# The latent keys of the second layer projected one unit earlier, and their squares one unit earlier

## The edit

TensorE's projection of the latent keys moves from step 1 of a batch to step 0, and VectorE's copy, squares, sum and scaling of them from step 2 to step 1. The separate wait for the copied input at step 0 goes, since `latent` begins with the same wait. No operation is added or taken away.

```diff
@@ SecondPrepare.tensor
                 if step == 0:
-                    pe.wait_ge(self.y_copied, c + 1)
-                if step == 1:
                     self.latent(pe, c)
                 if step == 5:
                     self.turn_kv(pe, c)
@@ SecondPrepare.vector
-                if step == 2:
+                if step == 1:
                     self.squares(dve, c)
                 if step == 5:
                     self.scale_kv(dve, c)
```

## The computation

```python
x = x + 0.5 * _L1_ffn_ref(_layernorm(x), ...)          # linear layer
# attention of the second layer, on y = _layernorm(x)
kv_c = y @ W_kv                                          # latent keys, 32 wide
kv_c = kv_c * rsqrt(mean(kv_c * kv_c, -1) + EPS) * g_kv
q_c = y @ W_q
k_content, v = heads(kv_c @ W_kdec), heads(kv_c @ W_vdec)
q_content = heads(q_c @ W_qdec)
k_rope, q_rope = rotate(heads(y @ W_krope)), rotate(heads(q_c @ W_qrope))
```

## Where the time went without the edit

| | |
|---|---|
| median of 3 runs | 2123.01 us (2120.31 to 2126.08) |
| profiled execution: its time, its span | 2120.07 us, 2118.0 us |
| granted TensorE clock, mean of the span | 0.93 |
| busy shares of the span | TensorE 87%, VectorE 74%, ScalarE 63%, GpSimd 9% |
| rotary units of the first, second, third batch start on VectorE at | 1216.27, 1271.99, 1327.23 us |

### One profiled run, no edit

How to read it: one execution, slowest core, us unless ns; L and a number is a source line. 1 busy time by engine, 2 the same in 40 slices (tenths; PEclk the granted TensorE clock), 3 DMA queues, 4 the chain that set the end, 5 groups by cost and what they waited for, 6 DMA issues and landing times. The chain is left out here.

```text
span 2118.0 us, 31875 instructions
## 1 busy us (share of the span) xinstructions
PE 1840.3 (87%) x11023; PEld 800.0 (38%) x11023; DVE 1568.5 (74%) x2703; ACT 1329.8 (63%) x2731; POOL 186.9 (9%) x426
## 2 busy tenths in 40 slices
PE   2676789999999999979666499997999999999995
PEld 1454312222222222236455344432444444444453
DVE  6997699999999999943498577675666666666652
ACT  2443638888888888866354267763666565665652
POOL 3002610000000000010000100001000000000010
PEclk9777969999999999999878699997999999999996
DMA  2000510011011011000000136642333434343301
GB/s 53 1 1 30 140 38 23 22 30 37 22 30 37 22 31 36 7 16 1 1 0 0 38 105 209 223 160 81 103 107 110 126 106 126 95 116 109 110 11 53
DMA packets 61510, 135.86 MB, mean 64 GB/s; under 512 B 15149, under 2 KB 27782, under 8 KB 53658
## 3 DMA queue, kind: packets, MB, share of 16 engines
q1 hardware_dynamic: 54534, 130.89, 20.8%
q10 hardware_dynamic: 6816, 2.95, 0.6%
HBM read 88.42 MB, written 45.38 MB: 63 GB/s over the span
## 5 line engine op out<-in xcount | busy, mean ns | idle before, releaser
L1944 ACT ACTIVATE p_probs<-banks 128x512 f32<-128x512 f32 (+3 forms) x1792 | 876.0, 553 | 336.9 <-PE banks L1833 326.5
L1895 DVE TENSOR_REDUCE p_rowmax<-banks 128x1 f32<-128x1024 f32 x512 | 603.2, 1220 | 45.8 <-PE banks L1809 31.2
L1899 DVE CUSTOM_DVE_ANT_0 p_masked_scores<-banks,p_unmasked 128x896 f32<-128x896 f32 (+7 forms) x512 | 381.0, 757 | 214.5 <-issue 186.9
L1851 PE MATMUL banks<-p_probs,p_v 128*32 128x512 f32 (+3 forms) x3584 | 433.9, 560 | 5.9 <-ACT p_outs L1910 5.2
L1833 PE MATMUL banks<-second_q,second_k 120*128 120x512 bf16 (+7 forms) x1056 | 248.7, 330 | 4.3 <-ACT p_probs L1944 4.1
L1833 PE MATMUL banks<-first_q,first_k 51*128 51x512 bf16 x704 | 236.3, 384 | 5.5 <-ACT p_probs L1944 4.0
L1809 PE MATMUL banks<-first_k,first_q 48*128 48x512 bf16 x704 | 219.6, 401 | 14.0 <-PEq L838 8.6
L1833 PE MATMUL banks<-p_q,p_k 51*128 51x512 bf16 (+8 forms) x800 | 221.1, 348 | 0.2 <-ACT p_probs L1944 0.2
L1809 PE MATMUL banks<-second_k,second_q 120*128 120x512 bf16 (+3 forms) x528 | 148.5, 340 | 14.9 <-DVE p_maxes L1899 10.0
L1809 PE MATMUL banks<-p_k,p_q 48*128 48x512 bf16 (+4 forms) x560 | 158.9, 357 | 1.6 <-DVE p_maxes L1899 1.2
L1833 PEld LDWEIGHTS banks<-first_q,first_k 51*128 51x128 bf16 x704 | 64.8, 94 | 217.7 <-ACT p_probs L1944 169.1
(11 more groups left out here) (218 smaller groups left out, 2234.2 us busy)
## 6 DMA issues: line engine op xcount, KB each, us to landing
second_q<-second_q_parts SPq DMA_DIRECT2D x66, 320.0 KB
second_k<-second_k_parts SPq DMA_DIRECT2D x66, 320.0 KB
second_k_parts<-p_parts SPq DMA_DIRECT2D x16, 768.0 KB, 3.6
second_q_parts<-p_parts SPq DMA_DIRECT2D x16, 768.0 KB, 3.5
p_q<-second_q_parts SPq DMA_DIRECT2D x30, 320.0 KB
p_k<-second_k_parts SPq DMA_DIRECT2D x30, 320.0 KB
attention_out<-p_outs SPq DMA_DIRECT2D x256, 18.0 KB
first_k_parts<-p_parts SPq DMA_DIRECT2D x16, 192.0 KB, 3.2
```

The costliest lines, as they stand in the source:

```text
L1851: last = nc.tensor.matmul(big[32 * j:32 * j + 32, OUT, c0:BANK], vs[g % SLOTS][:, kt, j, :], probs[:, n % PROBS, j, c0:BANK], start=(kt == ...
L1895: nc.vector.tensor_reduce(rowmax[:, x, at:at + 1], src[:, 0:w], AX.X, ALU.max, negate=True).then_inc(found, FOUND)
L1899: nc.vector.tensor_tensor_reduce(masked_scores[:, find_no(i, n) % FIND_SLOTS, 0:w], src[:, 0:w], unmasked[:, S - w:S], 1.0, NEG, ALU.add, ...
L1944: nc.scalar.activation(probs[:, n % PROBS, heads[u % HG], c0:BANK], big[:, score_bank(slot), c0:BANK], ACT.Exp, scale=scale).then_inc(exp_ ...
```

## Forecast, written ahead of the run

The prediction took the chain of hand-overs between TensorE, VectorE and ScalarE at each batch's head as the bound. Three batches at 1.55 us plus 1.1 us for the first make 5.8 us; forecast 2128.5 us, range 2122 to 2133.

## Measured

The edit hardly moved the run time (+0.34%).

| | before | changed |
|---|---|---|
| median of 7 runs each | 2121.95 us | 2130.29 us (2126.24 to 2136.80) |
| ratio to before, 95% interval | | 1.0034 (1.0022 to 1.0047) |
| profiled execution: its time, its span | 2120.07 us, 2118.0 us | 2126.24 us, 2124.1 us |
| the stage: first copy of its input to the attention's first matmul | 225.75 us | 233.29 us |
| first batch: from that copy to unit 4's rotation | 12.89 us | 15.81 us |

What follows compares the result with a forecast made beforehand.

Steps and rivals of the forecast that it cites:

- The sum of delays: Head of the four batches: three at 1.55 us and the first at an estimated 1.1 us make 5.8 us.
- The delay of unit 1 by 1.55 us in each later batch: VectorE: unit 0's later rotation, then the squares, make unit 1's rotation end near 1279.75 instead of 1278.19, 1.55 us later.
- That the projection of unit 1 keeps its place: TensorE: moving the 1.87 us latents ahead of unit 0 leaves the sum of work before unit 1's projection unchanged.
- That the squares cost nothing where they stood: VectorE, before the change: the squares ran ahead of a further idle 1.53 us of waiting for unit 4.
- That an earlier power buys nothing: Scaling of the latents: it stands behind unit 4's rotation, which moves later with unit 1's cast; no gain.
- That nothing behind it takes the delay up: Rest of the batch: work is in order on every engine, with no slack seen to absorb the 5.8 us.
- The first batch at an estimated 1.1 us: Head of the first batch, which starts with an empty pipeline: a delay estimated at 1.1 us.

## Review

### Why the prediction was right, and where its sum was short

**The cause.** Units 0 and 1 of a batch are its first rotary keys, unit 4 is the next; a rotation is VectorE's work on such a unit. The latents are TensorE's projection of the latent keys, the squares VectorE's copy, square and sum of them. In the later batches either move alone is all but free, and both together are not: with only the latents moved on TensorE the kernel took 1.0004 (0.9993 to 1.0015) of the time before and a batch 55.34 us, with only the squares moved on VectorE 0.9997 (0.9984 to 1.0010) and 55.28 us, with both 1.0034 (1.0022 to 1.0047) and 56.75 us, where a batch took 55.24 us before. Before, VectorE waited 1.50 us between the rotations of units 0 and 1, while TensorE projected the latents. Moved ahead of unit 0, the latents delay unit 0's rotation and so use that wait up. The squares, moved ahead of unit 1's rotation, need the same wait for their 1.53 us. One idle time was spent twice, which delays unit 1's rotation, ScalarE's cast of it, TensorE's subtraction, the projection of unit 4, and with it the batch.

**The outcome.** The forecast was 2128.5 us, within 2122 to 2133; 2130.29 us was measured. The largest chance, 0.52, stood on a change within 0.3%, and 0.40 on slower; the measured 0.34% (0.22 to 0.47) lies at that border, on the side of slower. The sum of delays was 5.8 us, and the stage grew by 7.54.

**The delay of unit 1 by 1.55 us in each later batch: right.** The period of a batch grew by 1.51 us. In the changed kernel the squares ended at 1279.88 and unit 1's rotation started at 1279.91, although its projection had ended at 1278.19. The Trainium skill ("TensorE: Matmul & The Clock Gate", in the section "Architectural detail: the array is 16× 32×32, not 1× 128×128") says that ScalarE and VectorE take their work in strict order; this start agrees with it.

**That the projection of unit 1 keeps its place, so that the latents' 1.87 us cost nothing by themselves: right in the later batches.** With the latents moved alone the later batches grew by 0.10 us. In the first batch it did not hold: with the change the projection of unit 1 ended 9.61 us after the first copy of the input (1221.92 - 1212.31), where it had ended 7.95 us after it (1220.98 - 1213.03).

**That the squares cost nothing where they stood: right.** With their multiplication done four times over, which is 1.37 us more work, a later batch grew by 0.01 us at the old place and by 1.39 us at the new one.

**That an earlier power buys nothing: right.** In the changed kernel the squares ended at 1279.88, GpSimd's power started at 1279.96, took 1.64 us and was done at 1281.60, and the scaling of the latents, which needs this power, started at 1287.13, right behind unit 4's rotation.

**That nothing behind it takes the delay up: right.** The stage grew by 7.54 us, the time by 7.2 (4.7 to 10.0).

**The first batch at an estimated 1.1 us: mis-sized.** The prediction added three batches at 1.55 us and the first, with its empty pipeline, at 1.1 us. This last term is the one that failed. It was 2.92 us up to unit 4's rotation (15.81 - 12.89), and the sum should have been 3 x 1.51 + 2.92 = 7.45 us where 5.8 was forecast. With the first batch alone put back as it was, the kernel took 1.0020 (1.0007 to 1.0032) of the time before, 4.2 us more, and the stage 4.55 us more.

Two things were short. First, the prediction shows no working for the 1.1 us, and its own sum for a later batch gives more when it is done with the rows of the first. VectorE's timeline of the kernel before, first batch (start us, us, engine, line, operation, tiles, count; in brackets the idle time before and what ended it):

```profile
1218.71 0.70 DVE L898 TENSOR_TENSOR banks<-banks,p_rot 128x512 f32<-128x512 f32 x1
1221.02 0.70 DVE L884 TENSOR_TENSOR banks<-banks,p_cos 128x512 f32<-128x512 f32 x1 [1.61 <-PE banks L864]
...
1222.67 0.70 DVE L898 TENSOR_TENSOR banks<-banks,p_rot 128x512 f32<-128x512 f32 x1
```

and of the changed kernel:

```profile
1221.41 0.70 DVE L898 TENSOR_TENSOR banks<-banks,p_rot 128x512 f32<-128x512 f32 x1
...
1223.58 0.70 DVE L884 TENSOR_TENSOR banks<-banks,p_cos 128x512 f32<-128x512 f32 x1
...
1224.97 0.70 DVE L898 TENSOR_TENSOR banks<-banks,p_rot 128x512 f32<-128x512 f32 x1
```

Unit 0's rotation ended at 1219.41 before. The latents took 2.38 us in this batch, the squares take 1.53 and unit 1 some 2.0, so unit 1 would end near 1225.3 where it ended at 1223.37. That is an estimate of 1.95 us, and not 1.1. Second, the latents themselves became longer at their new place, 3.62 us; with these the same sum gives 3.2 us. Unit 1's rotation ended 3.02 us later, counted from the first copy of the input (1225.67 - 1212.31 = 13.36 us, and 1223.37 - 1213.03 = 10.34).

The latents became longer with TensorE's clock. This batch begins, before and after, at a granted clock of 0.50, the 1.2 GHz level, shortly after TensorE had stood idle for 9.05 us. In the timelines of TensorE (start us, us, engine, line, operation, tiles, count; in brackets the idle time before), the kernel before:

```profile
1217.67 2.38 PE L2235 MATMUL banks<-p_w_kv,p_xn_t 128*128 128x32 f32 x16
1219.88 1.10 PE L864 MATMUL banks<-p_xn_t,p_w_krope 128*128 128x512 f32 x2
```

and the changed kernel:

```profile
1213.38 3.62 PE L2235 MATMUL banks<-p_w_kv,p_xn_t 128*128 128x32 f32 x16 [1.16 <-ACT p_xn_t L2180]
...
1220.37 1.55 PE L864 MATMUL banks<-p_xn_t,p_w_krope 128*128 128x512 f32 x2
```

First in the batch the latents took 3.62 us where they had taken 2.38, and unit 1's projection, still behind them, 1.55 us for 1.10. The windows show the clock (window; its length, then busy us and count of PE, PEld, DVE, ACT and POOL, the granted clock, the share of the DMA engines, GB/s). The kernel before:

```profile
1218.50:1219.00 0.50, 0.50 (x6) 0.50 (x5) 0.40 (x2) 0.00 (x0) 0.00 (x0) 0.78 0.00 0
1219.00:1220.00 1.00, 1.00 (x11) 1.00 (x11) 0.41 (x1) 0.56 (x1) 0.00 (x0) 1.00 0.00 0
```

The changed kernel:

```profile
1219.00:1220.00 1.00, 1.00 (x2) 0.34 (x1) 0.68 (x1) 0.00 (x0) 0.00 (x0) 0.50 0.00 0
...
1221.00:1221.50 0.50, 0.50 (x2) 0.14 (x1) 0.40 (x2) 0.00 (x0) 0.00 (x0) 0.57 0.00 0
1221.50:1222.00 0.50, 0.50 (x2) 0.25 (x2) 0.50 (x1) 0.00 (x0) 0.00 (x0) 1.00 0.00 0
```

Before, full clock came near 1218.7, within the latents; with the change near 1221.4, within unit 1's projection, although TensorE had begun the batch 0.7 us earlier. The Trainium skill ("TensorE: Matmul & The Clock Gate", section "What's actually happening") says that the clock is low by default and that activity releases it; the traces agree, with 0.50 behind 9.05 us of idle time and 1.00 later in the same batch, with TensorE at work. The later rise goes with the latents' place: in the traces of all three kernels that have them first in the batch, full clock came within the projections of unit 1 and its partner, and in those of all four that have them second, within the latents. Why the order of the same work moves it, no run isolated. With the latents moved alone the first batch reached unit 4 in 15.01 us, 2.12 more than before, and with the squares moved alone in 13.18 us, 0.29 more. So most of the first batch's 2.92 us goes with the latents' new place.

### What to carry to other kernels

Two moves that each fit into an idle time may want the same idle time: list the idle times that a change spends, engine by engine, and spend each once. An operation whose result is needed late belongs behind the one on which other engines wait; on an in-order engine "earlier" is a price, not a gain, unless somebody waits for it. Cost the first pass through a pipeline by itself, with its own rows and at the clock that they show, and allow for that clock to rise at another point once the order of the work has changed.

### What the runs showed that was not expected

The first batch ran on a clock that neither move was about. In the changed kernel full clock came 9.1 us after the first copy of the input, where it had come 5.7 us after it. In two runs in which the multiplication of the squares was done four times over, in the kernel before and in the changed one, it fell back to 0.50 within the first batch, after TensorE had stood waiting: in the kernel before with the repeats for 2.06 us, from 1226.46 to 1228.52. Without the repeats TensorE waited 1.91 us at that place and the clock stayed at 1.00; what made the difference no run isolated. With the fall the step from unit 4 to unit 5 took 1.53 us more, as much as the change itself costs a batch, while the 1.37 us of repeats cost only 0.32 us of that batch up to unit 4. So in this batch a short delay on VectorE was followed by a longer one through TensorE's clock.
